# The attention step of a graph and expert network on one core: values ahead of all transposes, and other banks for the transposed blocks

**Profiler page.** The page is one execution under the profiler, slowest core; times in us unless marked ns, Lnnn a source line. Parts: engine busy times, 40 slices in busy tenths (PEclk is TensorE's granted clock), DMA queues, the critical chain, the costliest instruction groups (busy, mean ns, idle before and its releaser), DMA issues. The chain is left out here.

```text
span 1515.1 us, 24614 instructions
## 1 busy us (share of the span) xinstructions
PE 1431.1 (94%) x8028; PEld 921.8 (61%) x8029; DVE 736.7 (49%) x1546; ACT 470.4 (31%) x1153; POOL 226.3 (15%) x355
## 2 busy tenths in 40 slices
PE   7999999999989999999998999999899999889969
PEld 3488874455457777777455666666445555656642
DVE  7299966572157777777563222222250011633421
ACT  4299970021045555555111111111350012201111
POOL 2033330000000000000212222222330000012224
PEclk8999999999999999999999999999999999789998
DMA  5000000020000000000525999999630000823326
GB/s 150 0 1 0 0 28 0 0 84 0 0 29 2 2 2 2 1 2 1 156 68 174 326 324 322 319 322 325 179 83 0 0 0 0 286 54 118 125 92 181
DMA packets 94020, 142.39 MB, mean 94 GB/s; under 512 B 13245, under 2 KB 50515, under 8 KB 93823
## 3 DMA queue, kind: packets, MB, share of 16 engines
q1 hardware_dynamic: 69267, 97.52, 20.9%
q0 software_dynamic: 14976, 26.81, 6.4%
q10 hardware_dynamic: 9708, 17.12, 3.4%
HBM read 115.09 MB, written 26.29 MB: 93 GB/s over the span
## 5 line engine op out<-in xcount | busy, mean ns | idle before, releaser
L915 DVE TENSOR_REDUCE b_row_max<-ps 125x1 f32<-125x1251 f32 x80 | 116.4, 1455 | 60.0 <-PE ps L814 60.0
L1169 PEld LDWEIGHTS ps<-b_r 128*128 128x128 f32 x1024 | 124.3, 192 | 34.0 <-issue 32.5
L1169 PE MATMUL ps<-b_r 128*128 128x78 f32 x1024 | 122.2, 272 | 1.1 <-DVE b_r L1231 1.1
L1178 PE MATMUL ps<-b_r 128*78 128x512 f32 x256 | 121.6, 598 | 0.0
L503 PE MATMUL ps<-b_r 125*125 125x160 f32 x660 | 118.3, 315 | 0.0
L475 ACT ACTIVATE b_r<-b_r 125x125 f32<-125x125 f32 x330 | 107.8, 389 | 14.9 <-DVE b_r L427 10.6
L1215 ACT ACTIVATE b_r<-ps,b_r 128x78 f32<-128x78 f32 x128 | 34.6, 322 | 229.0 <-PE ps L1169 229.0
L109 PE MATMUL ps<-b_ones_bf 125*128 125x512 bf16 x371 | 88.4, 398 | 12.9 <-PEq L1129 3.3
L814 PE MATMUL ps<-b_r 64*125 64x417 f32 (+1 forms) x480 | 94.9, 524 | 3.1 <-DVE ps L935 1.2
L848 PE MATMUL ps<-b_r 125*64 125x125 f32 x1600 | 94.7, 272 | 1.1 <-DVE b_r L875 1.1
L1073 POOL TENSOR_TENSOR b_x<-b_x,b_r 125x512 f32<-125x512 f32 x10 | 12.7, 1268 | 544.5 <-DVE b_r L1019 544.5
(11 more groups left out here) (259 smaller groups left out, 2268.0 us busy)
## 6 DMA issues: line engine op xcount, KB each, us to landing
b_r<-L_ffn_w SPq DMA_DIRECT2D x128, 512.0 KB
y<-b_r ACTq DMA_DIRECT2D x64, 156.0 KB
b_r<-L_ffn_W SPq DMA_DIRECT2D x2, 4096.0 KB, 20.1
y<-b_r ACTq DMA_DIRECT2D x24, 256.0 KB, 2.3
rows<-b_r SPq DMA_DIRECT2D x2, 2400.0 KB
out<-b_x SPq DMA_DIRECT2D x10, 240.0 KB
y<-b_r SPq DMA_DIRECT2D x1, 2048.0 KB, 12.4
b_x<-x SPq DMA_DIRECT2D x2, 960.0 KB
```

The source lines that it names most:

```text
L915: link(dve.tensor_reduce(T.row_max[:, slot:slot + 1], T.ps[:P, 3 * h:3 * h + 3, 0:CW], AX.XY, ALU.max))
L1169: last = pe.matmul(T.ps[:, 2 + r % 2, f * CAP:(f + 1) * CAP], T.ew1[r % WS][:, k, f * 128:(f + 1) * 128], T.ex_t[:, r % 2, k, :], start=(k ...
L1178: last = pe.matmul(T.ps[:CAP, 4 + r % 2, :], T.eh[:, r % 2, f, :], T.ew2[r % WS][:, f, :], start=(f == 0), stop=(f == FK - 1))
```

**Starting point.**

| what | value |
|---|---|
| time, median of 3 runs | 1520.57 us |
| profiled execution, span | 1515.1 us |
| TensorE matmul busy | 1431.1 us, 94% of the span |
| VectorE, ScalarE, GpSimd busy | 49%, 31%, 15% |
| scores (L814) | 480 matmul records, 94.9 us busy, 3.1 us idle before |
| values (L848) | 1600 matmul records, 94.7 us busy, 1.1 us idle before |
| maxima (L915), VectorE | 80 of 1455 ns, 60.0 us idle before, all behind L814 |
| steady attention step, 546.63 to 554.00 us | 7.37 us, TensorE busy 7.34, granted clock 1.00 |

**Task.**

```python
q = (x1 @ wq).reshape(B, S, NH, dh)
k = (x1 @ wk).reshape(B, S, NH, dh)
v = (x1 @ wv).reshape(B, S, NH, dh)
scores = jnp.einsum('bqhd,bkhd->bhqk', q, k) * dh ** (-0.5)
p = jax.nn.softmax(scores, axis=-1)
attn_out = jnp.einsum('bhqk,bkhd->bqhd', p, v).reshape(B, S, H) @ wo
```

**Change tried.** In an iteration TensorE now does the scores of step n, the values of step n-2 and then, in one run, all five groups and the inverse of step n-1; before, group 0 stood between scores and values. Group 1 moves from a spare bank to bank 0, group 2 to bank 1, group 4 to a spare bank. ScalarE copies groups 2 and 4 in place of 0 and 3, both behind its exponentials; VectorE copies 0, 1 and 3. The general wait for a bank and for an exponential ahead of each group is replaced by single waits: ahead of group 1 for the first head's exponential of the step that follows, ahead of group 3 for the output of the values, ahead of group 4 for the copy of group 0.

```diff
     TURNS_OF = (((0, 0), (0, 1), (0, 2), (0, 3)), ((0, 4), (0, 5), (0, 6), (0, 7)), ((0, 8), (0, 9), (1, 8), (1, 9)),
                 ((1, 0), (1, 1), (1, 2), (1, 3)), ((1, 4), (1, 5), (1, 6), (1, 7)))
     VALUES, INVERSE = 5, 6
-    IN_SCORES = {2: 0, 4: 1, INVERSE: 2}
+    IN_SCORES = {1: 0, 2: 1, INVERSE: 2}
+    BY_ACT, BY_DVE = (2, 4), (0, 1, 3)
 
     def kept(n):
         return 0 <= n < len(steps)
 
     uses, act_order, dve_order = [], [], []
     for n in range(len(steps) + 2):
-        if kept(n - 1):
-            uses += [(0, n - 1)]
-            act_order += [(0, n - 1), (3, n - 1), (INVERSE, n - 1)]
         if kept(n - 2):
             uses += [(VALUES, n - 2)]
             dve_order += [(VALUES, n - 2)]
         if kept(n - 1):
-            uses += [(g, n - 1) for g in (1, 2, 3, 4, INVERSE)]
-            dve_order += [(1, n - 1), (2, n - 1), (4, n - 1)]
+            uses += [(g, n - 1) for g in (0, 1, 2, 3, 4, INVERSE)]
+            act_order += [(g, n - 1) for g in (*BY_ACT, INVERSE)]
+            dve_order += [(g, n - 1) for g in BY_DVE]
     place_of = {u: i for i, u in enumerate(uses)}
     spare = [u for u in uses if u[0] not in IN_SCORES]
     spare_place = {u: i for i, u in enumerate(spare)}
@@ -808,7 +807,7 @@
                     pe.wait_ge(S.exp_done, 2 * n)
                 for c, (c0, width) in enumerate(CHUNKS):
                     if kept(n - 2):
-                        wait_emptied(pe, ((2, 4, INVERSE)[c], n - 2))
+                        wait_emptied(pe, ((1, 2, INVERSE)[c], n - 2))
                     for h in range(2):
                         b = DH * h
                         last = pe.matmul(T.ps[:P, 3 * h + c, 0:width], T.qt[b:b + DH, m, t * P:(t + 1) * P],
@@ -816,32 +815,35 @@
                         if c == len(CHUNKS) - 1:
                             last.then_inc(S.scores_done, 1)
 
-            def take_bank(use):
-                if use[0] in IN_SCORES:
-                    pe.wait_ge(S.exp_done, 2 * min(use[1] + 1, len(steps) - 1) + 1)
-                elif spare_place[use] >= 2:
-                    wait_emptied(pe, spare[spare_place[use] - 2])
-
             def turn(n, g):
-                take_bank((g, n))
-                pe.wait_ge(S.exp_done, 2 * n + (1 if g < 2 else 2))
                 for i, (h, t) in enumerate(TURNS_OF[g]):
                     last = pe.transpose(T.ps[:P, bank_of((g, n)), i * P:(i + 1) * P],
                                         T.probs[2 * (n % 2) + h][:, t * P:(t + 1) * P], T.ident[:P, :P])
                 last.then_inc(S.bank_filled, 1)
 
-            def turn_inverse(n):
-                take_bank((INVERSE, n))
+            def turns(n):
+
+                if not kept(n + 1):
+                    pe.wait_ge(S.exp_done, 2 * n + 2)
+                turn(n, 0)
                 pe.wait_ge(S.inverse_ready, n + 1)
+                if kept(n + 1):
+                    pe.wait_ge(S.exp_done, 2 * (n + 1) + 1)
+                turn(n, 1)
+                turn(n, 2)
+                if kept(n - 1):
+                    wait_emptied(pe, (VALUES, n - 1))
+                turn(n, 3)
+                wait_emptied(pe, (0, n))
+                turn(n, 4)
                 pe.transpose(T.ps[:, bank_of((INVERSE, n)), 0:P],
                              T.inverse_rows[:, n % 2, :], T.ident[:P, :P])\
                   .then_inc(S.bank_filled, 1)
 
             def values(n):
                 m, _ = steps[n]
-                take_bank((VALUES, n))
-                wait_emptied(pe, (3, n))
-                wait_emptied(pe, (4, n))
+                wait_emptied(pe, (BY_DVE[-1], n))
+                wait_emptied(pe, (BY_ACT[-1], n))
                 for k in range(NT):
                     for h in range(2):
                         b = DH * h
@@ -855,14 +857,10 @@
                     scores(n)
                 if n == 0:
                     keep_busy(pe, T, 6, 18)
-                if kept(n - 1):
-                    turn(n - 1, 0)
                 if kept(n - 2):
                     values(n - 2)
                 if kept(n - 1):
-                    for g in (1, 2, 3, 4):
-                        turn(n - 1, g)
-                    turn_inverse(n - 1)
+                    turns(n - 1)
 
         def empty_turned(engine, copy, n, g, emptied):
 
@@ -896,13 +894,12 @@
                 copy(T.inverse_t[:, n % 2, :], T.ps[:, bank_of((INVERSE, n)), 0:P]).then_inc(S.act_emptied, 1)
 
             for n in range(len(steps) + 2):
-                if kept(n - 1):
-                    empty_turned(act, copy, n - 1, 0, S.act_emptied)
                 if kept(n):
                     exponentials(n, 0)
                     exponentials(n, 1)
                 if kept(n - 1):
-                    empty_turned(act, copy, n - 1, 3, S.act_emptied)
+                    for g in BY_ACT:
+                        empty_turned(act, copy, n - 1, g, S.act_emptied)
                     empty_inverse(n - 1)
 
         @block.vector
@@ -942,7 +939,7 @@
                 if kept(n - 2):
                     output(n - 2)
                 if kept(n - 1):
-                    for g in (1, 2, 4):
+                    for g in BY_DVE:
                         empty_turned(dve, dve.tensor_copy, n - 1, g, S.dve_emptied)
 
 
```

**Estimate beforehand.** TensorE, bound by its own work at 7.37 us a step, would wait for the exponential: 5.44 + 0.06 + 2.14 = 7.64 us, 0.27 longer. Over some 38 steps, 1520.6 + 10.3 = 1530.9; predicted 1531 us, range 1522 to 1538.

**Outcome.** Change in run time: +0.65%.

The kernel after took 1531.41 us in the median of 8 runs (1525.55 to 1533.82), the kernel before 1522.65 us in 8 runs taken with them (1516.29 to 1525.28). The ratio is 1.0065 with a 95% interval of 1.0043 to 1.0087: slower by about 10 us (0.0065 x 1522.65 = 9.9).

A forecast was written before the change was run, and what follows sets the result against it.

The forecast's parts named there:

- three terms of its sum: In a steady attention step: exponential done after 5.44 us, 0.06 until transposes begin, 2.14 for four groups and inverse.
- the waits that were taken out: Waits removed from TensorE's attention step: already satisfied before, so removing them gives almost nothing.
- one saved switch between kinds of work: TensorE's steady step: group 0 costs 0.63 us at the head, about 0.44 inside a run, saving 0.19 a step.
- The strongest way to the other side: Attention step: exponential some 0.4 us earlier, no wait, saved switch remains, 1513 us; faster by over 0.5% given 0.09.

**Why the prediction was right, and where its terms were off.**

**The direction and the size were right.** The prediction said that the attention step would grow from 7.37 to 7.64 us, because TensorE would have to wait for an exponential, and the kernel to 1531 us. Measured: 7.63 us and 1531.4 us, 0.65% slower. Such closeness is partly luck, as three terms of its sum were off and cancelled (below).

**The main cause is that the second transpose group now stands behind the first head's exponential of the next step.** Before, it went into a spare bank, and only three groups had to follow that exponential. After the change it goes into a score bank, so that four groups and the inverse follow. That exponential ends 5.47 us after the scores of its step began, and TensorE has only some 5.04 us of other work until then. With the bank map alone changed, and the old order and the old division of the copies kept, a step was 7.57 us, 0.20 of the 0.26 us, and the kernel took 1529.6 us, against 1531.4 for the whole change and 1521.2 to 1522.7 for the kernel before. With the row maxima taken over a third of the keys, so that the exponential ended 0.86 us earlier, the changed kernel had a step of 7.08 us and took 1507.2 us. The same cut in the kernel before brought the exponential 0.54 us forward and left the step at 7.37 us. The wait therefore costs 0.55 us a step; the joined transposes and a shorter gap ahead of the scores give 0.29 back, and 0.26 are left.

**The prediction held the waits that were taken out to be met, so that they give almost nothing. One wait that was changed with them was not free.** In the kernel before the scores followed the inverse after 0.30 us; in the four kernels with the new order, the new map or both it was 0.19 to 0.21. The old scores needed the bank of the third group, and VectorE's copy of that group ended at 553.86 us, 0.14 before they began:

```profile
553.19 0.67 DVE L872 COPY b_r<-ps 125x500 f32<-125x500 f32 x1
...
553.70 0.27 PE L836 MATMUL ps<-b_ident,b_w_a 125*128 125x125 f32 x1
...
554.00 2.37 PE L814 MATMUL ps<-b_r 64*125 64x417 f32 x12
```

One step later it is the same (copy done at 561.23, scores at 561.38). The profile names no releaser there. But in the second step of the kernel with the new order and the old map, where it does name the copy of this group (by ScalarE, done at 434.59), the scores began at 434.74, as long after it. With the new map the scores ask for the second group, which is copied earlier. So some 0.10 us a step fit this wait; no run changed it alone.

**The gain of the new order was too small in the sum.** The prediction had one saved switch between kinds of work, 0.19 us a step. With the exponential out of the way (short maxima in both kernels) the two orders differ by 7.37 - 7.08 = 0.29 us: the switch and those 0.10.
**Three terms of the loop were off and cancelled.** The prediction added 5.44 us to the end of the exponential, 0.06 until TensorE starts, and 2.14 from there to the next scores. Measured were 5.47, 0.15 and 2.01. The 0.06 came from the one place where the old trace shows TensorE waiting for that exponential. The 2.01 no longer holds the start of a new kind of work behind the values (0.03) nor the late copy (0.10). So 5.47 + 0.15 + 2.01 = 7.63.

**The strongest way to the other side did not happen.** It supposed an exponential 0.4 us earlier, no wait, and a kernel at 1513 us. The run with the exponential 0.86 us earlier shows what that would bring: no wait, and 1507.2 us, of which 2.6 us against the kernel before come from the first two steps of the attention (13.06 against 15.64) and not from the steady ones.

**Outside the steady steps** the second step of the attention is 0.56 us longer (9.11 against 8.55 from its scores to the next) and the last two iterations are 0.6 longer, which the prediction left out. The 37 steps between are together 9.55 longer (282.63 against 273.08), which makes the 10.7 us between the two traces' attentions.

**What to carry to other kernels.**

When independent work is used to cover a chain that runs on other engines, count what may run before the chain's result is needed, and what must follow it: the loop lasts at least chain plus what follows. Moving one piece to the far side, here by giving it another bank, adds its whole length to that bound. Here the bound was an estimated 7.2 us before (5.44 + 0.06 + 2.14 - 0.44, from the old trace), below the 7.37 of TensorE's own work, and the moved group brought it to 7.63, above it, although the engine's own work fell to 7.08. So a choice of buffers is a choice of order, and a busy share of 94% hides both: read the step, row by row.

**What the runs showed of the hardware that was not expected.**

The granted clock of TensorE fell to its lower level around one long wait in the second step of the attention, but not always. The views of windows of this stretch, first before (2.10 us idle ahead of it), then of the kernel with the new order and the old bank map (also 2.10 us idle):

```profile
432.80:436.30 3.50, 3.50 (x15) 3.09 (x17) 1.92 (x5) 2.26 (x4) 0.00 (x0) 0.53 0.00 0
```

```profile
432.60:434.70 2.10, 1.94 (x13) 1.52 (x13) 1.89 (x5) 1.98 (x4) 0.00 (x0) 1.00 0.00 0
```

Before, the twelve transposes behind the wait ran at a mean clock of 0.53 of 2.4 GHz, so mostly at 1.2 GHz. From their start to the next scores it took 3.02 us, where the same code with short maxima (1.52 us idle, clock 1.00) took 1.61: the lower clock cost some 1.4 us. After 2.62 us idle the kernel after also fell (0.55), after 2.53 us the one with the bank map alone too (0.51); after 1.75 us the changed kernel with short maxima did not (1.00). With the 0.3 us waits of the steady steps it stayed at 1.00 from 530 to 680 us. What decides it after 2.1 us, where two single executions differ, stays open.

The clock came back while TensorE did nothing but transposes. In the kernel after these began at 432.89 us, the clock was 0.50 in the stretch from 435.00 to 435.50 and 1.00 from 436.00 to 436.40, and the next scores began at 436.38:

```profile
435.00:435.50 0.50, 0.50 (x4) 0.50 (x4) 0.00 (x0) 0.50 (x1) 0.00 (x0) 0.50 0.00 0
435.50:436.00 0.50, 0.50 (x5) 0.50 (x4) 0.22 (x1) 0.03 (x1) 0.00 (x0) 0.53 0.00 0
436.00:436.40 0.40, 0.40 (x6) 0.24 (x5) 0.40 (x2) 0.02 (x1) 0.00 (x0) 1.00 0.00 0
```

The start of TensorE's work behind what it waited for came in two sizes. It was 0.05 or 0.06 us for the transposes behind the exponential in the kernel before (second step, 432.72 to 432.78), with the bank map alone (every step), and for the third group of the kernel with the new order and the old map (432.56 to 432.61, second step). It was 0.15 us in the kernel after (556.44 to 556.59), in its second step too (432.74 to 432.89), and 0.14 for the second group with the new order and the old map (552.67 to 552.81). It does not go by what TensorE did before: transposes came before it in both sizes. What differs in the programs is that in the cases of 0.14 and 0.15 another wait, for the inverse and already met, stands directly ahead of the one that holds TensorE up; the change moved it there from the inverse's own place behind the groups. The scores of the kernel before, whose wait for the third group's copy stands behind one for the exponentials, fit too, with 0.14. No run changed this alone, so the cause is not shown.
